# Waits, loads and row statistics moved in a graph-and-transformer kernel: x read in pieces, statistics of the second norm taken with the cells, V's products behind those of q and k

**Profiler page.** The page is one execution under the profiler, slowest core; times in us unless marked ns, Lnnn a source line. Parts: engine busy times, 40 slices in busy tenths (PEclk is TensorE's granted clock), DMA queues, the critical chain, the costliest instruction groups (busy, mean ns, idle before and its releaser), DMA issues. The chain is left out here.

```text
span 1696.6 us, 19581 instructions
## 1 busy us (share of the span) xinstructions
PE 1463.6 (86%) x7830; PEld 692.7 (41%) x7830; DVE 1069.1 (63%) x1436; ACT 652.3 (38%) x581; POOL 101.0 (6%) x109
## 2 busy tenths in 40 slices
PE   3898996789999999998983458898999999989992
PEld 2443346344444444443442112222222332457772
DVE  4555544688888888884574747677676655035654
ACT  3000000586777767673433201232323434533330
POOL 0000000000000000000000000000000001700256
PEclk9899998889999999999986758999999999989996
DMA  4475730332323232200106230000000001112223
GB/s 154 161 249 193 235 123 2 133 113 89 113 81 121 81 120 82 101 20 2 40 0 199 52 108 1 1 1 1 1 1 1 1 1 43 55 38 57 69 84 101
DMA packets 55981, 128.45 MB, mean 76 GB/s; under 512 B 6757, under 2 KB 40333, under 8 KB 52173
## 3 DMA queue, kind: packets, MB, share of 16 engines
q1 hardware_dynamic: 52557, 120.31, 21.2%
q0 software_dynamic: 3328, 6.82, 1.3%
HBM read 109.52 MB, written 13.76 MB: 73 GB/s over the span
## 5 line engine op out<-in xcount | busy, mean ns | idle before, releaser
L640 PE MATMUL m_G<-room,m_hw 128*128 128x512 f32 (+1 forms) x1092 | 442.5, 565 | 6.5 <-DVE room L582 6.5
L1582 DVE TENSOR_REDUCE t_pm<-t_M 128x1 f32<-128x512 f32 (+3 forms) x392 | 233.3, 631 | 149.6 <-PE t_M L1439 84.4
L640 PEld LDWEIGHTS m_G<-room,m_hw 128*128 128x128 f32 x1092 | 208.5, 191 | 242.5 <-issue 225.7
L1542 ACT ACTIVATE t_pt<-t_S 128x2048 f32<-128x2048 f32 (+1 forms) x110 | 168.5, 1532 | 345.9 <-PE t_S L1487 197.8
L1439 PE MATMUL t_M<-KA,QA 96*128 96x512 bf16 (+3 forms) x392 | 136.3, 389 | 64.0 <-DMA x_plan<-in_plan 36.4
L307 PE MATMUL a_ps<-a_at,H 128*128 128x512 f32 (+1 forms) x364 | 164.9, 596 | 10.8 <-DVE a_mm L257 10.8
L582 DVE TENSOR_TENSOR room<-room 128x3328 f32<-128x3328 f32 x42 | 150.8, 3618 | 6.8 <-ACT room L610 4.1
L576 DVE TENSOR_SCALAR room<-NM,Ecol 128x3328 f32<-128x3328 f32 x52 | 101.5, 1953 | 66.0 <-PE m_G L640 64.2
L1439 PEld LDWEIGHTS t_M<-KA,QA 96*128 96x128 bf16 x392 | 35.1, 98 | 237.6 <-DVE t_pm L1582 165.4
L1481 PE MATMUL t_S<-Q,K 32*128 32x512 f32 (+3 forms) x880 | 108.8, 564 | 3.0 <-ACT t_pt L1542 0.3
L612 ACT ACTIVATE room<-room 128x3328 f32<-128x3328 f32 x26 | 77.4, 2977 | 80.6 <-DVE room L576 80.6
(11 more groups left out here) (287 smaller groups left out, 1725.8 us busy)
## 6 DMA issues: line engine op xcount, KB each, us to landing
a_at<-in_adjT SPq DMA_DIRECT2D x26, 896.0 KB, 4.7
room<-in_adjT SPq DMA_DIRECT2D x14, 1664.0 KB, 6.9
a_at<-in_adjT SPq DMA_DIRECT2D x26, 768.0 KB, 4.3
XR<-in_adjT SPq DMA_DIRECT2D x6, 1664.0 KB, 7.0
H<-in_adjT SPq DMA_DIRECT2D x6, 1664.0 KB, 6.7
e_xt<-xtable SPq DMA_DIRECT2D x15, 256.0 KB, 2.9
ytable<-e_y SPq DMA_DIRECT2D x15, 256.0 KB, 2.4
q_cs<-in_rope SPq DMA_DIRECT2D x1, 3328.0 KB, 10.8
```

The source lines that it names most:

```text
L640: m = pe.matmul(G[:, k, 0:w], hw[:, b % 2, h * C:(h + 1) * C], ys[n % NY][:, c0:c0 + w], start=(n == 0), stop=(n == HEADS * NB - 1), skip_ ...
L1542: a.activation(pt[:, n % 2, :, col:w], S[:, :, col:w], ACT.Exp, scale=float(HD) ** -0.5).then_inc(s_e, 1)
L1582: v.tensor_reduce(pm[:, kc, h, s:s + 1], bank[:, 0:w], AX, ALU.max).then_inc(s_mr, 1)
```

**Timings so far.**

| | us |
|---|---|
| median of 3 runs (lowest to highest) | 1700.58 (1698.59 to 1704.62) |
| the profiled execution | 1698.44 |
| its span in the trace | 1696.6 |
| PE busy | 1463.6 (86%) |
| DVE busy | 1069.1 (63%) |
| ACT busy | 652.3 (38%) |
| POOL busy | 101.0 (6%) |

**Computes.**

```python
x = x + gnn(layernorm(x), adj, adj, ...)        # GRU cells and three graph-attention heads
x = x + ffn(layernorm(x)[None], ...)[0]         # attention and a mixture of experts

def ffn(x, ...):                                # T = 3327 rows, C = 128, 4 heads of 32, 2 KV heads
    h = rmsnorm(x, ln1_w)
    q, k, v = h @ wq.T, h @ wk.T, h @ wv.T      # then rotary embedding of q and k
    att = softmax(causal(q @ k.T / sqrt(32)))
    x = x + (att @ v) @ wo.T
    flat = rmsnorm(x, ln2_w)
    weights = top2(softmax(flat @ router_w.T))  # of 8 experts
    return x + sum_e weights[e] * (silu(flat @ w1[e].T) * (flat @ w3[e].T)) @ w2[e].T
```

**Modification.**

- Start: x is loaded by seven DMAs, one for each piece and with a semaphore each; DVE sums, averages and centres a piece as it lands.
- Cells: PE's turning waits piece by piece. Behind each piece of the update DVE waits for its own results and makes `nmean` (the negative mean). ACT squares the rows of x itself, with `nmean` as bias and sums in `spread`, writing the squares over `mix` and `pre`.
- The masks' stage keeps only the clearing of semaphores (`clear_semaphores`). The masks' load goes to the projections' stage, behind the rotary table on SP; the zero tile and the casts go to DVE's list behind the scaling of `R`, and the clearing of the tables to SP's list in attention, behind the four small tables.
- Projections: no means, centring or squares are left. `R` and `XL` are made block by block from x with two operands from tiles (`nmean` and a scale), `R` before the masks' casts, `XL` behind them. Turning uses banks 4 and 5. PE begins q and k with the first piece when `HT`'s first piece is there and the weights have landed. V's products come behind all pieces, in banks 4 to 7, when the sixth piece has been rotated, and ACT copies V at its end.
- Attention: the waits for `wo` and the four tables stand before the tasks that read them.

The diff, without part of its unchanged lines:

```diff
@@ -108,8 +108,9 @@
...
         sem = lambda name: ctx.enter_context(nc.semaphore(name))
-        s_x, s_dve, s_xc, s_var, s_rt, s_h = map(sem, ("n_x", "n_dve", "n_xc", "n_var", "n_rt", "n_h"))
-        T["first_sem"] = s_x.num
+        s_x = [sem(f"n_x{k}") for k in range(len(QCH))]
+        s_dve, s_xc, s_var, s_rt, s_h = map(sem, ("n_dve", "n_xc", "n_var", "n_rt", "n_h"))
+        T["first_sem"] = s_x[0].num
...
@@ -117,7 +118,9 @@
...
         def _(sp):
-            sp.dma_start(X, t["x"].rearrange("(b p) c -> p b c", p=P)).then_inc(s_x, 16)
+            rows = t["x"].rearrange("(b p) c -> p b c", p=P)
+            for k, (b0, nb) in enumerate(QCH):
+                sp.dma_start(X[:, b0:b0 + nb, :], rows[:, b0:b0 + nb, :]).then_inc(s_x[k], 16)
             for dst, src in ((T["eye"][:], t["eye"]), (T["noteye"][:], t["noteye"]),
...
@@ -137,10 +140,13 @@
...
             step(v.memset(T["U3"][:, :, 1, 0:1], 1.0))
-            v.wait_ge(s_x, 16)
-            step(v.tensor_reduce(mean[:], X, AX, ALU.add))
-            step(v.tensor_scalar(mean[:], mean[:], 1.0 / C, None, ALU.mult))
-            centre(v, X, H, mean[:], s_xc)
+            for k, (b0, nb) in enumerate(QCH):
+                some = slice(b0, b0 + nb)
+                v.wait_ge(s_x[k], 16)
+                step(v.tensor_reduce(mean[:, some], X[:, some, :], AX, ALU.add))
+                step(v.tensor_scalar(mean[:, some], mean[:, some], 1.0 / C, None, ALU.mult))
+                v.tensor_tensor(H[:, some, :], X[:, some, :], mean[:, some].unsqueeze(2).to_broadcast([P, nb, C]),
+                                ALU.subtract).then_inc(s_xc, 1)
             v.wait_ge(s_rt, 1)
...
@@ -1088,6 +1094,7 @@
...
                   "u_mix", "u_o", "u_to", "u_x2", "u_gfree"))
+        s_mean = sem("u_mean")
         s_gw = T["s_gw"]
...
@@ -1112,8 +1119,8 @@
...
             chunk_loop(pe, gates)
-            pe.wait_ge(s_o, 2 * nk)
             for k, (b0, nb) in enumerate(QCH):
+                pe.wait_ge(s_o, max(2 * nk - 1, 2 * k + 2))
                 if k >= 2:
...
@@ -1138,6 +1145,12 @@
...
             chunk_loop(a, act)
+            for k, (b0, nb) in enumerate(QCH):
+                a.wait_ge(s_mean, k + 1)
+                away = (mix, pre)[b0 // 16].rearrange("p g (b c) -> p (g b) c", c=C)
+                for b in range(b0, b0 + nb):
+                    a.activation(away[:, b % 16, :], X[:, b, :], ACT.Square,
+                                 bias=T["nmean"][:, b:b + 1], accum_out=T["spread"][:, b:b + 1])
...
@@ -1181,11 +1194,15 @@
...
             v.wait_ge(s_in, 16)
-            for b in range(NB):
-                v.wait_ge(s_to, b // 4 + 1)
-                v.scalar_tensor_tensor(X[:, b, :], ps[:, (b // 4) % 2, (b % 4) * P:(b % 4 + 1) * P],
-                                       T["dcol"][:, b:b + 1], X[:, b, :], ALU.mult, ALU.add,
-                                       accum_out=T["sums"][:, b:b + 1]).then_inc(s_x2, 1)
+            for k, (b0, nb) in enumerate(QCH):
+                v.wait_ge(s_to, k + 1)
+                for b in range(b0, b0 + nb):
+                    v.scalar_tensor_tensor(X[:, b, :], ps[:, k % 2, (b - b0) * P:(b - b0 + 1) * P],
+                                           T["dcol"][:, b:b + 1], X[:, b, :], ALU.mult, ALU.add,
+                                           accum_out=T["sums"][:, b:b + 1]).then_inc(s_x2, 1)
+                v.wait_ge(s_x2, b0 + nb)
+                v.tensor_scalar(T["nmean"][:, b0:b0 + nb], T["sums"][:, b0:b0 + nb], -1.0 / C, None,
+                                ALU.mult).then_inc(s_mean, 1)
...
@@ -1228,17 +1245,18 @@
...
         ps = ctx.enter_context(nc.psum_tensor("q_ps", [P, 8, BANK], F32))
-        sq = r = T["R"]
-        mean, var, ms = tile("mean", [P, NB]), tile("var_", [P, NB]), tile("ms", [P, NB])
+        r = T["R"]
+        mean, var, ms = tile("mean", [P, NB]), T["spread"], tile("ms", [P, NB])
         ln = tile("ln", [P, 1])
...
         rot = tile("rot", [P, 2, 2, BANK])
-        s_in, s_cs, s_dve, s_xc, s_var, s_rt, s_ms, s_rt2, s_r, s_tr, s_ht = map(
-            sem, ("in", "cs", "dve", "xc", "var", "rt", "ms", "rt2", "r", "tr", "ht"))
-        s_v, s_vc, s_mm, s_slot, s_add, s_hi, s_part = map(
-            sem, ("v", "vc", "mm", "slot", "add", "hi", "part"))
+        masks = tile("masks", [P, 6, P])
+        s_in, s_cs, s_dve, s_rt, s_ms, s_rt2, s_r, s_tr, s_ht = map(
+            sem, ("in", "cs", "dve", "rt", "ms", "rt2", "r", "tr", "ht"))
+        s_v, s_mm, s_slot, s_add, s_hi, s_part, s_masks = map(
+            sem, ("v", "mm", "slot", "add", "hi", "part", "masks"))
         NIN = 6
...
@@ -1248,6 +1266,7 @@
...
             sp.dma_start(cs[:], t["rope"]).then_inc(s_cs, 16)
+            sp.dma_start(masks[:], t["masks"].rearrange("p (k c) -> p k c", k=6)).then_inc(s_masks, 16)
             sp.wait_ge(s_part, 2 * GROUPS[1] // BANK)
...
@@ -1256,25 +1275,27 @@
...
             step = chain(v, s_dve)
-            step(v.tensor_scalar(mean[:], T["sums"], 1.0 / C, None, ALU.mult))
-            centre(v, X, XL, mean[:], s_xc)
             v.wait_ge(s_rt, 1)
...
-            step(v.tensor_tensor(ms[:], var[:], mean[:], ALU.mult))
+            step(v.tensor_tensor(ms[:], var, mean[:], ALU.mult))
             step(v.tensor_tensor(ms[:], ms[:], mean[:], ALU.mult))
...
             v.wait_ge(s_rt2, 1)
-            step(v.reciprocal(var[:], ms[:]))
-            step(v.tensor_tensor(var[:], var[:], mean[:], ALU.mult))
-            scale_rows(v, r, XL, var[:], s_r)
-            v.wait_ge(s_r, nk)
-            v.tensor_tensor(XL, XL, mean[:].unsqueeze(2).to_broadcast([P, NB, C]), ALU.mult)
-            for k in range(NV):
-                nb = min(8, NB - 8 * k)
-                v.wait_ge(s_v, k + 1)
-                v.tensor_copy(V[:, 8 * k:8 * k + nb, :],
-                              ps[:, 4 + k, 0:nb * KVD].rearrange("p (b d) -> p b d", b=nb)).then_inc(s_vc, 1)
+            step(v.reciprocal(var, ms[:]))
+            step(v.tensor_tensor(var, var, mean[:], ALU.mult))
+            for b0, nb in QCH:
+                for b in range(b0, b0 + nb):
+                    m = v.tensor_scalar(r[:, b, :], X[:, b, :], T["nmean"][:, b:b + 1], var[:, b:b + 1],
+                                        ALU.add, ALU.mult)
+                m.then_inc(s_r, 1)
+            v.memset(T["zero"][:], 0.0)
+            v.wait_ge(s_masks, 16)
+            for i, name in enumerate(("cmask", "cmaskT", "eyeb", "two", "tri", "oneb")):
+                v.tensor_copy(T[name][:], masks[:, i, :])
+            for b in range(NB):
+                m = v.tensor_scalar(XL[:, b, :], X[:, b, :], T["nmean"][:, b:b + 1], mean[:, b:b + 1],
+                                    ALU.add, ALU.mult)
...
@@ -1301,37 +1322,41 @@
...
         def _(a):
-            spread_of(a, XL, sq, var[:], ms[:], T["eps"][:, 0:1], s_xc, s_var, s_rt)
+            a.activation(ms[:], var, ACT.Sqrt, bias=T["eps"][:, 0:1], scale=1.0 / C).then_inc(s_rt, 1)
             a.wait_ge(s_ms, 1)
...
             a.wait_ge(s_in, 16 * NIN)
-            turned_to(a, s_tr, s_ht, ps, HT, ln[:])
+            turned_to(a, s_tr, s_ht, ps[:, 4:6, :], HT, ln[:])
             for c, (b0, nb) in enumerate(QCH):
...
                     a.copy(hi[:, i, cols], full[:, cols]).then_inc(s_hi, 1)
+            for k in range(NV):
+                nb = min(8, NB - 8 * k)
+                a.wait_ge(s_v, k + 1)
+                a.copy(V[:, 8 * k:8 * k + nb, :], ps[:, 4 + k, 0:nb * KVD].rearrange("p (b d) -> p b d", b=nb))
...
         def _(pe):
-            transpose_all(pe, ps, r, T["eye"][:], s_tr, s_ht, s_src=s_r)
-            pe.wait_ge(s_ht, nk)
-            for b in range(NB):
-                m = pe.matmul(ps[:, 4 + b // 8, (b % 8) * KVD:(b % 8 + 1) * KVD],
-                              HT[:, b * P:(b + 1) * P], wv[:], start=True, stop=True)
-                if b % 8 == 7 or b == NB - 1:
-                    m.then_inc(s_v, 1)
+            transpose_all(pe, ps[:, 4:6, :], r, T["eye"][:], s_tr, s_ht, s_src=s_r)
+            pe.wait_ge(s_in, 16 * NIN)
             for c, (b0, nb) in enumerate(QCH):
...
                 h = HT[:, b0 * P:b0 * P + w]
-                if c == 1:
-                    pe.wait_ge(s_vc, NV)
+                pe.wait_ge(s_ht, 1 if c == 0 else nk)
                 if c >= 2:
...
                 pe.matmul(ps[:, base + 3, 0:w], wkp[:], h, start=True, stop=True).then_inc(s_mm, 1)
+            pe.wait_ge(s_slot, 4 * (nk - 1))
+            for b in range(NB):
+                m = pe.matmul(ps[:, 4 + b // 8, (b % 8) * KVD:(b % 8 + 1) * KVD],
+                              HT[:, b * P:(b + 1) * P], wv[:], start=True, stop=True)
+                if b % 8 == 7 or b == NB - 1:
+                    m.then_inc(s_v, 1)
...
@@ -1406,6 +1431,9 @@
...
                 sp.dma_start(dst[:], t[name]).then_inc(E["s_in"], 16)
+            for table, span in zip(T["xtable"], SPAN):
+                sp.dma_start(table.rearrange("(t p) c -> p t c", p=P),
```

(36 more changed lines are left out.)

**Predicted.** PE is nearest to full, but the change touches three stretches where PE idles, waiting on DVE/ACT chains and a small-table DMA. Gains 6.6+14.2+23.0=43.8 off 1698.44 give 1654.6, said as 1655 us, range 1643 to 1666.

**After the run.** The kernel now needs 2.6% less time.

| | before | after |
|---|---|---|
| median of 4 runs, us (lowest to highest) | 1700.68 (1698.59 to 1704.62) | 1655.32 (1654.31 to 1657.06) |
| profiled execution, us (span) | 1698.44 (1696.6) | 1654.48 (1652.7) |
| PE busy, us | 1463.6 | 1468.8 |

The ratio is 0.9737, with a 95% interval of 0.9723 to 0.9751: 2.6% faster. The forecast was 1655, range 1643 to 1666.

What follows compares the result with a forecast made beforehand.

Steps and rivals of the forecast that it cites:

- Step 1: Start: x loaded in seven pieces lets DVE and ACT work as they land; gain 6.6 us.
- Step 2: Cells' end: update starts 1.3 us sooner, but ACT's squares at 0.39 each make the block end 2.8 later.
- Step 3: Masks' block: loads, casts and clears go, leaving 1.4 us instead of 11.5; gain 10.1.
- Step 4 and 5: Projections: 8.65 us of statistics fall away, R's scaling starts at 899.4; 26 block operations at 0.245 take 6.4.
- Step 6: Ahead of the rotation: masks land 1.0 us behind rope, at 910.7; rotation starts at 918.0, a gain of 14.2.
- Rival (a): Projections: masks overtake rope and land before R is done, rotation near 913; 1650 us; chance 0.10.
- Step 7: Rotation to attention: 32.9+3.5 us instead of 59.4, with V's tail taken as 2.6; gain 23.0 (26.1 to 19.2).
- rival (d): Clock: V at 1.2 GHz throughout, 1659 us; or 2.4 GHz through V and opening, 1646; chance 0.12 both ways.
- (e): Attention: PE enters at 1.2 GHz and doesn't get out of it; 1699 us or above; chance 0.02.
- (f): Attention's opening waits for some other DMA and the 23 us don't come; 1678 us; chance 0.04.
- (b): Block operations and squares near their lower bounds, 2.8 and 2.1 us less; 1650; chance 0.14.
- (c): Start: the pieces of x land together, 4.8 us lost; 1660; chance 0.08.

Runs made afterwards that it cites:

- the trial without the move: Changed kernel with means, centring, squares and broadcast scalings of R and XL back at the head of the projections: 1650.98 us.
- waits back: Changed kernel with PE's waits for wo and the tables ahead of attention's opening again, and DVE's ahead of its choosing: 1679.38 us.
- V split: Changed kernel with the last piece's products in two banks, so 16 of V's 26 blocks follow at once and 10 wait: 1650.27 us.
- masks first: Changed kernel with the masks' DMA issued ahead of the rope table's: 1649.25 us.
- four squares on DVE: Changed kernel with the cells' end squares of the last four of 26 blocks on DVE instead of ACT: 1652.76 us.
- waits alone: Kernel before with only attention's three waits (wo, and the tables on PE and DVE) moved to their readers: 1676.09 us.
- opening kept busy: The first combined kernel plus four 128x512 matmuls without a reader behind V, ahead of attention's opening: 1643.51 us.
- the first combined kernel: Changed kernel with V split, four squares on DVE, and XL and the masks' casts on ACT: 1641.50 us.
- V between the pieces: Changed kernel with V's 52 matmuls between the q and k products of the first and second pieces: 1653.09 us.
- V's pause filled: Changed kernel with six further matmuls, read by nothing, behind the last piece's products and ahead of V's wait: 1651.45 us.

**Why the prediction was right.**

The path was right in all three stretches, and the total was closer than its terms. On the profiled execution 1654.48 came out for 1654.6: at the start 0.2 more was gained than forecast, in the middle 1.0 more, behind it 0.7 less, and attention took 0.3 longer. That these cancel is luck. The steps, with 6.77 added to times of the changed kernel where they are compared with the prediction's clock times:

- **Step 1**, 6.6: 6.34 at PE's first matmul. Centring ended at 14.56 (forecast 14.4), the squares at 15.48 (15.2); DVE began 0.7 earlier than assumed and then took 0.9 longer, 0.35 of it waiting for the third piece. Putting x back cost 7.2 and showed the cause.
- **Step 2**, squares to 894.5: they ended at 887.57, that is 894.3 on the clock of the kernel before. The price of the operand, 0.1 us taken from an activation 26 times as wide, held: 0.385 a square.
- **Step 3**, transition 1.4: mis-sized. From the last square to SP's first issue it is 0.72.
- **Step 4 and 5**: R started at 898.5 (forecast 899.4, and 0.7 of that is step 3). Block operations 0.26, not 0.245. The Trainium skill (VectorE: DVE Perf Modes, the section on the TRN2 errata) warned of many small operations with an operand in SBUF; both estimates from it, 3.3 and 5.8 us for 26 blocks, were below the measured 6.76, and its direction was right: the broadcast in the trial without the move takes 3.62 for the same columns. What these steps did not say is that their own terms, 8.65 less 2.8 (squares), 2.4 (R) and 2.8 (XL, forecast at 6.4 where the one product takes 3.62), leave under 1 us for the move, and that the move also gives up an earlier start of the rope and mask loads, behind which DVE then waits. The sum was right; the experiment shows that this edit inside it loses about 3 as it stands.
- **Step 6**, masks 1.0 behind rope, DVE idle 4.9: idle 4.19; rope landed 10.8 and the masks 11.3 after issues 0.48 apart. Rotation at 917.06 for 918.0. Rival (a), the masks landing first, did not occur: they landed 1.0 behind rope. `eye` pointed the right way, and moving the issue showed what the order costs.
- **Step 7**, gain 23.0: 22.3, with one term too low and one too high. The step had V begin at the lower clock and recover, "since 52 close products should bring the clock back". The reverse happened: V began at 1.00, fell to 0.50 and stayed there to its end, so its tail is 4.4, not 2.6. That is the first way of rival (d), whose price was too high: at 0.50 throughout the tail was put at 6.4. (The text writes 32.9 for DVE's end but counts V's tail from the last residual, 32.4 behind the rotation's start.) The third piece's products did begin at 0.50, but were done at 918.45, before DVE asked at 918.93; their 0.9 was nothing. The waits themselves gave 26.6 at the opening; the step's 59.4 less 32.9 is 26.5.
- Moved clears: SP issued them at 972.49, behind the plan and 25 us into attention, and attention took as long as before from the opening on (705.3 and 705.0). Rivals (e) and (f) did not occur; (b) and (c) neither.

6.77, 15.16 and 22.32 make 44.25 at the opening; the span is shorter by 43.9.

**What to carry to other kernels.**

Look for the program's first reader of what a wait guards: the waits alone, on small tables queued behind 36 stacking DMAs, were worth 24 of the 45 us. When work is moved off a path, add up what it makes slower where it lands (a pointer operand on ACT, 26 small operations for one broadcast, a later start for the next stage's loads) and ask what the freed time is then spent waiting for; here it was a 384 KB load, and swapping two lines was worth 6 us, and turned a move that lost 3 into one that is some 1 ahead. A short pause ahead of a burst of matmuls can cost more than the pause: here 2.9 us of it made 6.0 us of products take 10.6. Independent products in the pause avoid it.

**What the hardware showed unexpectedly.**

**Behind a pause of 2.9 us the clock fell to half for most of V**, though PE had been at 1.00 for most of the pieces before it (10.55 against 6.02 us); the pauses of 1.2 us between those pieces left it at 1.00. In all six traces with this pause the clock was still 1.00 in the pause itself. It fell when PE was busy again, between 0.0 and 1.8 us into V, and did not come back in the 8 to 11 us of close products that were left. The Trainium skill (TensorE: Matmul & The Clock Gate, Part 1) has the clock lost after an idle stretch, and these rows agree.

**Attention itself takes 702 to 709 us from the opening to the end, in kernels that differ only ahead of it and in where its waits and clears stand**, and the granted clock of its first 30 us goes with it. From each profiled execution, span less the opening's start:

| kernel | opening to end, us | granted clock in the 10 us slices from the opening |
|---|---|---|
| waits back | 702.1 | 0.50, 0.67, 0.77, 1.00 |
| V split | 703.1 | 0.50, 0.67, 0.76, 1.00 |
| masks first | 703.7 | 0.50, 0.67, 0.55, 1.00 |
| four squares on DVE | 703.8 | 0.50, 0.67, 0.77, 1.00 |
| before | 705.0 | 0.50, 0.50, 0.50, 0.79 |
| changed | 705.3 | 0.50, 0.50, 0.50, 0.79 |
| waits alone | 708.8 | 0.50, 0.50, 0.50, 0.83 |
| opening kept busy | 708.8 | 0.65, 0.50, 0.50, 0.82 |

The other five fall into the same two groups: x in one piece (703.9) has a second slice of 0.67; the first combined kernel (704.7), V between the pieces (705.0), statistics back (705.6) and V's pause filled (708.2) have 0.50 in the second and third. So in the quicker group the clock rose in the second slice, not in the first as the expectation of the last experiment has it. One kernel alone spreads as widely: the five runs of the one with V's pause filled went from 1648.7 (mean granted clock 0.939) to 1655.5 (0.932). The cells' update, too, starts between 875.0 and 878.4 in kernels whose program up to there is the same. These are reasons why medians here move by 2 to 3 us that no edit explains, and why small edits are read from the stretch that they touch. That the clock causes the difference in attention is not shown. What decides when the clock returns, and what makes 705 or 709 of the same start, stays open; keeping PE busy up to the opening did not bring it back sooner.
